# Graph kernel: 42 of 53 edge groups of the Sage passes by slots, the rest in gathered chunks of 1024 edges

### What is the reference?

```python
msgs = h[src]
agg = jax.ops.segment_sum(msgs, dst, num_segments=num_nodes)
mean = agg / jnp.maximum(deg, 1.0)[:, None]
return mean @ W_l + b_l + h @ W_r
```

### Which lines change?

Of the 53 groups the Sage passes do 42 by slots (`XG`), 161280 edges. The last 38720 edges are done in chunks of 1024, one beside each group: the last 42 of the 196 chunks, with the targets of the edges that a group has already done masked (the first three chunks and half of the fourth). For a chunk GpSimd fetches 8 x 128 rows of 192 bf16 from `sage_rows`, a DRAM copy of `T` that the phase ahead of a pass now stores; VectorE makes one 128x1024 bf16 one-hot, TensorE does 24 matmuls of 128 columns in 8 of the group's steps, and VectorE adds a 64x128 window to `acc`. The group's window and the chunk's share a PSUM bank and take turns in it. Each pass sets the bases in a block of its own and clears GpSimd's counters at its end. The block behind the passes reads `src` from `src_kept`, written at the start.

```diff
+XG = 42
+        src_kept = dram("src_kept", (P, C * TPC), I32)
+        sage_rows = dram("sage_rows", (NPAD, 3 * D), BF16)
...
         def slot_sums(name):
...
-                    run_steps(eng, 2 * STEPS, NGR // 2, STEPS, stages)
+                    run_steps(eng, 2 * STEPS, XG // 2, 0, stages)
...
+                with nc.Block() as block:
+                    @block.vector
+                    def _(dve):
+                        move_bases(dve, True)
...
+                        def pool_chunks(pool):
+                            for n in range(XG):
+                                need(pool, S["csum"], n - 1)
+                                for j in range(TPC):
+                                    pool.indirect_dma_start(chunk_rows[n % 2][:, j, :], None, sage_rows, bass.IndirectOffsetOnAxis(
+                                        ap=chunk_src[:, n, j:j + 1], axis=0)).then_inc(chunk_in[n % 2], 16)
+
+                        def dve_chunk(dve, i, s):
...
+                            need(dve, S["coh"], n - 1)
+                            dve.tensor_scalar(chunk_off[k][:], chunk_dst[:, bass.ds(n, 1), :].rearrange("p o j -> p (o j)"), base_bc[:, bass.ds(n + (C - XG), 1)], None, ALU.subtract).then_inc(S["coff"], 1)
+                            need(dve, S["csum"], n - 1)
+                            dve.wait_ge(S["coff"], n + 1)
+                            pairs = chunk_off[k][:].rearrange("p (a o t) -> p a o t", o=1, t=2).broadcast_to([P, TPC // 2, P, 2])
+                            dve.tensor_tensor(chunk_oh[k][:], chunk_iota[:], pairs, ALU.is_equal).then_inc(S["coh"], 1)
+
+                        def dve_chunk_add(dve, i, s):
...
+                            dve.wait_ge(S["csum"], n + 1)
+                            need(dve, S["added"], n)
+                            need(dve, S["cadd"], n)
+                            w = acc[0:D, bass.ds(first, P)]
+                            dve.tensor_tensor(w, w, ps[0:D, 7, SB:SB + P], ALU.add).then_inc(S["cadd"], 1)
+
+                        def pe_chunk(pe, i, s):
+                            n, k, j = i * 2 + s // STEPS, s // STEPS, s % STEPS
+                            if j >= TPC:
+                                return
+                            if j == 0:
+                                need(pe, S["added"], n)
+                                need(pe, S["cadd"], n)
+                                pe.wait_ge(S["coh"], n + 1)
+                                pe.wait_ge(chunk_in[k], (i + 1) * (16 * TPC))
+                            for part in range(3):
+                                ins = pe.matmul(ps[0:D, 7, SB:SB + P], chunk_rows[k][:, j, part * D:(part + 1) * D], chunk_oh[k][:, j // 2, :, j % 2],
+                                                start=(j == 0 and part == 0), stop=(j == TPC - 1 and part == 2))
+                            if j == TPC - 1:
+                                ins.then_inc(S["csum"], 1)
...
-                                flow(dve, (0, dve_one_hots), (11, dve_reduce), (21, dve_add))
+                                flow(dve, (0, dve_one_hots), (18, dve_chunk), (11, dve_reduce), (21, dve_add), (33, dve_chunk_add))
...
-                                flow(pe, (0, pe_gather), (2, pe_sum), (16, pe_turn))
+                                flow(pe, (0, pe_gather), (2, pe_sum), (16, pe_turn), (23, pe_chunk))
...
+        chunk_src = chunks_kept.enter_context(nc.sbuf_tensor("chunk_src", [P, XG, TPC], I32))
+        chunk_dst = chunks_kept.enter_context(nc.sbuf_tensor("chunk_dst", [P, XG, TPC], F32))
+        chunk_iota = chunks_kept.enter_context(nc.sbuf_tensor("chunk_iota", [P, TPC // 2, P, 2], BF16))
...
         phase("after_att", "prop", {"v": [(1, "xc"), (1, "var"), (2, "rest"), (2, "own"), (1, "h"), (2, "lo")],
...
-              [])
+              [(sage_rows, "T", 3 * D, "pieces", 2)])
         slot_sums("sage1")
...
-              [])
+              [(sage_rows, "T", 3 * D, "pieces", 2)])
         slot_sums("sage2")
```

More of the change, by code:

```diff
@@ L348, in f @@
                         with nc.allow_non_contiguous_dma("a column of scores"):
-                            sp.dma_start(node_rows(table, g), group_of(T, g) if buf == "T" else src_of[buf][s][:, :, 0:cols]).then_inc(out_sem[k][s], 16)
+                            sp.dma_start(node_rows(table, g), group_of(T, g)[:, :, 0:cols] if buf == "T" else src_of[buf][s][:, :, 0:cols]).then_inc(out_sem[k][s], 16)
                     return f
@@ L1366, in next_slots @@
             dve.drain()
-            dve.tensor_tensor(last, w, gstate[:, 1:2], ALU.is_lt)
+            dve.tensor_tensor(last, w, gstate[:, windows:windows + 1], ALU.is_lt)
             dve.drain()
@@ L1769, in _ @@
                                 flow(act, (0, act_take))
+                            @block.gpsimd
+                            def _(pool):
+                                pool_chunks(pool)
                             @block.tensor
                             def _(pe):
-                                flow(pe, (0, pe_gather), (2, pe_sum), (16, pe_turn))
+                                flow(pe, (0, pe_gather), (2, pe_sum), (16, pe_turn), (23, pe_chunk))
                         with nc.Block() as block:
+                            @block.gpsimd
+                            def _(pool):
+                                for q in chunk_in:
+                                    pool.wait_ge(q, XG // 2 * (16 * TPC))
+                                pool.inc_swdge_sem(chunk_in, [XG // 2 * (16 * TPC)] * 2, mode="sub")
                             @block.sync
@@ L2043, in gnn_kernel, with _ @@
         att_slots()
+        chunks_kept = ExitStack()
+        chunk_src = chunks_kept.enter_context(nc.sbuf_tensor("chunk_src", [P, XG, TPC], I32))
+        chunk_dst = chunks_kept.enter_context(nc.sbuf_tensor("chunk_dst", [P, XG, TPC], F32))
+        chunk_iota = chunks_kept.enter_context(nc.sbuf_tensor("chunk_iota", [P, TPC // 2, P, 2], BF16))
+        first_edge = XG * GE - (C - XG) * CE
+        whole, part = first_edge // CE, first_edge % CE // TPC
+        assert XG % 2 == 0 and 0 <= first_edge and whole < XG and part % 32 == 0
+        s_chunks, s_masked = sem("chunk_columns"), sem("chunks_masked")
+        with nc.Block() as block:
+            @block.sync
+            def _(sp):
+                sp.dma_start(chunk_src[:].rearrange("p c j -> p (c j)"), src_kept[:, (C - XG) * TPC:]).then_inc(s_chunks, 16)
+                sp.dma_start(chunk_dst[:].rearrange("p c j -> p (c j)"), dst_kept[:, (C - XG) * TPC:]).then_inc(s_chunks, 16)
+                sp.wait_ge(s_chunks, 32)
+            @block.vector
+            def _(dve):
+                dve.tensor_copy(chunk_iota[:], iota_f[:].rearrange("p (o n t) -> p o n t", o=1, t=1).broadcast_to([P, TPC // 2, P, 2])).then_inc(s_masked, 1)
+                dve.wait_ge(s_chunks, 32)
+                if whole:
+                    dve.memset(chunk_dst[:, 0:whole, :], -4.0 * P).then_inc(s_masked, 1)
+                if part:
+                    dve.memset(chunk_dst[0:part, whole, :], -4.0 * P).then_inc(s_masked, 1)
         phase("after_att", "prop", {"v": [(1, "xc"), (1, "var"), (2, "rest"), (2, "own"), (1, "h"), (2, "lo")],
```

46 lines of the change are left out of this document (37 added, 9 removed).

### What does the profiler show before the change?

The page is one execution under the profiler, slowest core; times in us unless marked ns, Lnnn a source line. Parts: engine busy times, 40 slices in busy tenths (PEclk is TensorE's granted clock), DMA queues, the critical chain, the costliest instruction groups (busy, mean ns, idle before and its releaser), DMA issues. The chain is left out here.

```text
span 9403.0 us, 265151 instructions
## 1 busy us (share of the span) xinstructions
PE 7528.1 (80%) x91323; PEld 7064.7 (75%) x91323; DVE 6605.3 (70%) x19944; ACT 3741.7 (40%) x6989; POOL 3350.5 (36%) x3255
## 2 busy tenths in 40 slices
PE   6577577777768888888886999899995778878777
PEld 6344577777657888888876999799984777777776
DVE  3999344444338999999996999689983555555554
ACT  1000222222225656665654777467761222222221
POOL 2677777777500000000000000000001777777774
PEclk9767788888759999999996999799995777777776
DMA  5311222222113222222221333123322111111111
GB/s 64 52 39 40 67 72 73 72 72 73 49 39 101 83 85 84 85 84 84 84 71 48 98 98 98 40 92 99 98 86 24 27 26 26 26 26 26 26 26 29
DMA packets 635318, 586.40 MB, mean 62 GB/s; under 512 B 377638, under 2 KB 481158, under 8 KB 634696
## 3 DMA queue, kind: packets, MB, share of 16 engines
q1 hardware_dynamic: 528824, 461.21, 17.9%
q0 software_dynamic: 104272, 117.41, 6.2%
q10 hardware_dynamic: 1728, 0.25, 0.0%
HBM read 538.95 MB, written 39.60 MB: 62 GB/s over the span
## 5 line engine op out<-in xcount | busy, mean ns | idle before, releaser
L787 POOL DMA_INDIRECT soft_G<-soft,soft_idx x1568 | 1555.6, 992 | 539.1 <-issue 473.0
L657 POOL MEMSET acc<- 96x1280 f32 x30 | 34.4, 1162 | 4638.2 <-POOLq L1330 2447.9
L1717 ACT ACTIVATE sage_G<-ps 128x384 bf16<-128x384 f32 (+1 forms) x2650 | 1284.2, 485 | 508.2 <-PE ps L1728 500.3
L1728 PE MATMUL ps<-T,sage_ohT 128*128 128x192 bf16 x10388 | 1305.5, 247 | 21.4 <-DVE sage_ohT L1685 17.8
L1740 PE MATMUL ps<-sage_G,sage_ohd 128*128 128x192 bf16 x10388 | 1287.1, 245 | 1.0 <-ACT sage_G L1717 1.0
L787 POOL DMA_INDIRECT msg_G<-msg_src,msg_idx x1176 | 1153.1, 981 | 364.2 <-issue 348.7
L1691 DVE TENSOR_SCALAR sage_ohd<-iota,sage_cols 128x256 bf16<-128x256 bf16 x5194 | 1140.8, 282 | 96.1 <-PE ps L1740 66.8
L1573 PE MATMUL ps<-att_far,att_ohT 128*128 128x65 bf16 x15582 | 945.1, 196 | 319.7 <-DVE att_ohT L1524 269.3
L1573 PEld LDWEIGHTS ps<-att_far,att_ohT 128*128 128x128 bf16 x15582 | 689.5, 100 | 389.3 <-DVE att_ohT L1524 283.1
L1573 PE MATMUL ps<-acc,att_ohT 128*128 128x65 bf16 x15582 | 942.0, 196 | 0.5 <-issue 0.5
L1728 PEld LDWEIGHTS ps<-T,sage_ohT 128*128 128x128 bf16 x10388 | 904.8, 98 | 34.6 <-DVE sage_ohT L1685 18.1
(11 more groups left out here) (443 smaller groups left out, 15924.3 us busy)
## 6 DMA issues: line engine op xcount, KB each, us to landing
sage_rows<-srow SPq DMA_DIRECT2D x424, 320.0 KB, 3.3
acc<-pair_rows SPq DMA_DIRECT2D x196, 448.0 KB, 3.7
att_rows<-pair_rows SPq DMA_DIRECT2D x147, 448.0 KB, 3.7
msg_edge<-edge_attr SPq DMA_DIRECT2D x196, 256.0 KB
sage_rows<-srow SPq DMA_DIRECT2D x106, 288.0 KB, 3.3
soft_G<-soft,soft_idx POOLq DMA_INDIRECT x1568
msg_G<-msg_src,msg_idx POOLq DMA_INDIRECT x1176
kept_rows<-acc POOLq DMA_DIRECT2D x49, 256.0 KB, 2.4
```

What stands on the lines that cost most here:

```text
L787: eng.indirect_dma_start(B["G"][h][:, j, :], None, src_table, bass.IndirectOffsetOnAxis(ap=B["idx"][h][:, j:j + 1], axis=0)).then_inc(gath ...
L1717: act.activation(G[s % RING][:, 0:m, :], ps[:, s % RING, 0:m * 3 * D].rearrange("p (c n) -> p c n", c=m), ACT.Copy).then_inc(S["taken"], 1)
L1728: ins = pe.matmul(ps[:, s % RING, c * 3 * D:(c + 1) * 3 * D], ohT[b][:, half, at:at + P], T[:, 2 * (2 * q + c) + half, 0:3 * D], start=(ha ...
```

### What were the times without the change?

| | |
|---|---|
| median of three runs | 9413.38 us |
| the profiled execution | 9405.75 us, span 9403.0 us |
| TensorE busy, matmuls / weight loads | 7528.1 us (80%) / 7064.7 us (75%) |
| VectorE busy | 6605.3 us (70%) |
| ScalarE busy | 3741.7 us (40%) |
| GpSimd busy | 3350.5 us (36%) |
| mean granted TensorE clock | 0.847 |
| bytes moved | 586.40 MB, 62 GB/s |

### Faster or slower?

The kernel now needs 1.0% less time.

The changed kernel takes **9316.75 us** (median) against 9414.31 us for the kernel before in the same rounds: a ratio of 0.9895, 95% interval 0.9875 to 0.9914. One of its four executions was a slow one (9760.41 us at a granted clock of 0.67 in place of 0.84), and the ratio leaves it out. The profiled execution takes 9313.31 us, its span is 9311.5 us. The forecast was 9323 us, with a range of 9205 to 9480.

A forecast was written before the change was run, and what follows sets the result against it. TensorE was taken to bound the Sage passes, VectorE 6% behind. Passes saving 108 us and +17.5 us around them gave -90 us: 9316 us profiled, 9323 us median, range 9205 to 9480.

The forecast's parts named there:

- What goes: Sage passes: eleven groups of 16.63 us fewer in each pass, all of it saved, 366 us before the remaining groups lengthen.
- TensorE's term: Sage group: 24 chunk matmuls at 66 ns add 1.6 us (1.3 to 1.9), so TensorE needs 18.2 us.
- The gathers' price: Sage group: each of eight gathers costs VectorE 0.24 to 0.36 us, taking the group from 18.2 to 19.7 us.
- TensorE's idle time before L1797 and L1809: Sign in the Sage passes: from 0 to 1.3 us a group, released by VectorE's one-hots; near nothing under rival A.
- my mechanism: Sage passes: GpSimd's gathers take turns with VectorE's one-hots and hold VectorE up, TensorE busy 92%, T = 19.7 us; chance 0.54.
- VectorE's part: Sage group: one-hot 0.6, subtraction 0.2 and addition 0.2 add 1.0 us; VectorE needs 16.6 us, under TensorE's 18.2.
- Rival A: Sage passes: gathers slip into VectorE's gaps and cost nothing, TensorE stays the bound, T = 18.3 us, 9205 us; chance 0.12.
- Rival B: Sage passes: back-to-back one-hots shut GpSimd out, TensorE waits for gathers at pe_chunk, T = 22 us, 9516 us; chance 0.22.
- Around the passes: Outside the Sage groups: stores of T +16, chunk tables +5.5, bases +5, ends +5, src reload -14, src copy 0; sum +17.5 us.

The follow-up runs named there:

- the pair without the chunk sums: The changed kernel with one chunk matmul of 24, with its gathers (9120.29 us) and with a constant in place of the gathered rows (9102.3 us).

### Why was the prediction right in number and wrong in its steps?

**What goes.** Eleven groups of 16.63 us in each pass: as forecast. With 366 us for them, the 93.7 us saved leave 3.24 us that each of the 84 groups got longer, and the groups in the stretch show the same (19.9 - 16.63).

**TensorE's term, the step that failed first.** "between the two I take 66 ns. That is 1.6 us (1.3 to 1.9), on the bound". A chunk matmul is 57 ns, 1.4 us for 24. Left out was what stands between them: the eight visits, each a change to 64-column weights and back, 0.21 us, 1.7 us a group. The whole term is 19.9 - 16.63 = 3.3 us, and TensorE needs 19.9 us, not 18.2. My upper bound, the 77 ns of L1583, came from a row with 128-column weights among others of 128, so it bounded the matmul, and rightly, but not the change. In the trace of before the only 64-column weights in the passes were the transposes, which show no gap.

**The gathers' price, the step that failed second.** "A gather shuts such an operation out for about 0.24 us", and "the two parts add up rather than even out": 1.5 us a group on the path. Measured: 0.04 us a gather in VectorE's mean, next to nothing on the path of this kernel (2.8 us in both passes), and 0.07 to 0.15 us a group in the pair without the chunk sums, where VectorE sets the pace. In the earlier trace rows a conversion that stands alone runs into a gather's end; among the chains of one-hots it is mostly the gather that waits, until the chain lets it in, and only one one-hot in 21 is held (over 350 ns). I carried the price of the one situation to the other. With the one-hot as weights it is nearer to mine, 0.13 us a gather in VectorE's mean. TensorE's idle time before L1797 and L1809, which I wanted at 1.3 us a group, is 29.1 us in 84 groups, 27.4 of them in four places.

**These two cancelled.** 18.2 + 1.5 was forecast, 18.2 + 1.7 came out, and that they met was luck. Nothing in the total could have told it; the row of busy times does, since TensorE stands at 199.81 and not at 184. Three of the signs that I had named for my mechanism came true beside it: gathers of 1.2 to 1.6 us (1.53 on average), one-hots above 282 ns (283), GpSimd idle between chunks. TensorE's idle time is the one that told. A second pair cancelled behind it: the passes saved 14 us less than forecast, and what is around them cost 16 us less.

**VectorE's part.** Forecast 1.0 us more; measured: the one-hot 0.69, the subtraction 0.23, the addition 0.28, 1.2 in all. Not forecast: ahead of the addition L1765 VectorE stands 0.57 us for "issue" (47.5 us in 84 groups). It reads the address for it there, but that is not enough of a cause: the group's own addition L1736 reads one in the same way and stands 1.6 us in 84 groups. The cause stays open. It cost nothing at 19.9 us a group.

**Rival A** had the gathers right ("the gathers cost nothing"), and its time of 9205 us was missed by the same TensorE term (1.6 us a group, some 134 us), less what came out cheaper around the passes. I gave 0.12 to the right mechanism. **Rival B** had the mechanism of the 4 us gathers right too, but not that anybody waits for them: the rows are due at step 23, two buffers leave GpSimd about a group of lead, and eight gathers of 1.53 + 0.30 us are 14.7 of 19.9 us. Taken without that slack it is real, 528 us with the clock's part in it. Its reading of the rule in the Trainium skill (SBUF — State Buffer, Who interferes with whom) was nearer to the trace than mine, as a statement on GpSimd.

**Around the passes,** forecast +17.5, measured +1.3. From the last write of T to the first one-hot it is 9.8 us in place of 5.6, +4.2, and +3.8 the second time, for which I had 8.0 + 2.5 each: a store of T for Sage lands in 3.3 us, and the bases are set while it and the first loads run. The block for the chunk tables took 2.5 of 5.5, the ends 1.8 of 5, the reload gave back 10 to 11 of 14, the copy of src at the start took 1.7 of 0. These come to about +3.5 us. Two shifts that the change doesn't explain stand beside them: the message layer starts 8 us later (1.7 of it the copy), and the softmax layer is 10 us shorter. They are not all: the first pass starts 20.8 us later, and the copy, the chunk tables and the store ahead of it make 8.4 of these. The causes were not looked for, and stay open.

### What carries over to other kernels?

A small piece of work that is spread over the steps to fill gaps pays its entry and exit at each step: before spreading, look at the start-to-start distances around it, and give it the weight layout of its neighbours, or do it in one go. Bound an added instruction by rows that have its neighbours too, not its shape alone. And a wait is priced by who waits for the waiter: the gathers' 4 us were free with two buffers and cost 6.3 us a group with one chunk's less lead, part of it by the clock that a stop of TensorE brings down.

### What did the runs show of the hardware?

- Matmuls with 64-column bf16 weights between such of 128 lose 0.09 us on the way in, 0.03 behind the first one and 0.09 on the way out; with 96 columns (and 96 output partitions) nothing; f32 transposes with 64-column weights nothing (0.22 us for two).
- A GpSimd gather beside unbroken chains of VectorE's one-hots mostly waits for the chain (up to 4.06 and 4.23 us in the rows shown, in place of 0.94), while the one-hots' mean goes from 276 to 283 ns. In the kernel with the one-hot as weights it goes to 297, with shorter gathers.
- Of two VectorE operations with an address read just ahead, one stands 0.57 us each time and the other hardly ever.
- Stops of TensorE of 4.0 to 6.0 us in a group brought the granted clock from 1.00 down to 0.50 for a part of the visits behind them (mean 0.88 in 5400 to 5600); behind stops of 1.1 us at most the visits took no longer.
